# A perceiver block on eight cores: delta without the matrix of deviations, last turnings reordered, yT and x3 in halves, three output groups in the second layer's first phase

**Trace summary.** One profiled execution on the slowest core, in us unless ns is written; L12 is line 12 of the kernel. 1 busy time (PEld: TensorE's weight loads), 2 busy tenths in 40 slices (PEclk: granted clock), 3 DMA queues, 4 the chain that ended last, 5 costly groups with the idle time before them and its releaser, 6 DMA issues.

```text
span 97.7 us, 1788 instructions; the slowest of 8 cores (95.8 to 97.7 us)
## 1 busy us (share of the span) xinstructions
PE 86.4 (88%) x642; PEld 72.7 (74%) x643; DVE 64.1 (66%) x151; ACT 57.5 (59%) x137; POOL 37.4 (38%) x53
## 2 busy tenths in 40 slices
PE   4967698958999979999999998989989989999990
PEld 1227697937899969999879876554759777989980
DVE  1360285599896758799877626478899931685551
ACT  5200170855678699995999803449999811746530
POOL 3000565992522799992000430099750810000000
PEclk9999999999999999999999999999999999999999
DMA  2599989999999988810000000000000000000001
GB/s 46 71 276 299 320 249 331 352 341 320 229 359 320 146 46 182 296 54 7 0 0 0 0 0 0 0 0 0 0 7 0 3 0 0 0 7 0 0 0 54
DMA packets 4168, 10.54 MB, mean 108 GB/s; under 512 B 576, under 2 KB 1472, under 8 KB 3648
## 3 DMA queue, kind: packets, MB, share of 16 engines
q1 hardware_dynamic: 4160, 10.43, 38.4%
HBM read 10.30 MB, written 0.13 MB: 107 GB/s over the span
## 4 chain that ended last, share of the span: by engine, by line
PE 57%; DVE 22%; DMA 7%; issue 5%; ACT 4%; POOLq 1%; POOL 1%; SPq 0%; DVEq 0%; ACTq 0%
PE ps L410 20%; PE ps L703 7%; DMA wq<-in_wq 7%; DVE probs L1004 4%; DVE qk_lo L988 4%; PE ps L612 4%; PE ps L537 4%; PE ps L402 3%; DVE terms L1112 3%; PE ps L495 3%; PE ps L403 2%; DVE driven L1105 2%; PE ps L730 2%; PE ps L646 2%; DVE pT_lo L1011 1%
## 5 line engine op out<-in xcount | busy, mean ns | idle before, releaser
L764 ACT ACTIVATE probs<-ps,neg_max 128x257 f32<-128x257 f32 x16 | 7.7, 481 | 7.1 <-DVE neg_max L995 7.1
L1021 DVE SCALAR_TENSOR_TENSOR zT<-last_probs,rows,ps 128x256 f32<-128x256 f32 x16 | 7.0, 476 | 3.6 <-PE ps L410 3.6
L755 ACT CAST qk_hi<-ps 128x512 fp32r<-128x512 f32 x8 | 4.1, 604 | 7.2 <-PE ps L452 7.2
L703 PE MATMUL ps<-h,w 128*128 128x256 f32 x64 | 8.2, 284 | 0.1
L703 PEld LDWEIGHTS ps<-h,w 128*128 128x128 f32 x64 | 7.8, 188 | 0.5 <-DVE h L1152 0.3
L630 PE MATMUL ps<-driven,tri_b 128*128 128x256 f32 x32 | 7.5, 381 | 0.5 <-DVE driven L1105 0.5
L410 PE MATMUL ps<-pT_hi,ctx_hi 128*128 128x256 f32 x32 | 6.7, 291 | 1.1 <-issue 1.0
L1004 DVE TENSOR_SCALAR probs<-probs,inv_sum 128x257 f32<-128x257 f32 x16 | 7.4, 508 | 0.3
L410 PE MATMUL ps<-ctxT_hi,qk_hi 128*128 128x258 f32 x32 | 7.2, 306 | 0.3 <-DVE qk_lo L988 0.3
L630 PEld LDWEIGHTS ps<-driven,tri_b 128*128 128x128 f32 x32 | 5.9, 190 | 2.0 <-issue 1.3
L417 PE MATMUL ps<-idle 128*128 128x512 bf16 x18 | 6.1, 474 | 1.2 <-DVE idle L938 1.2
(11 more groups left out here) (166 smaller groups left out, 230.0 us busy)
## 6 DMA issues: line engine op xcount, KB each, us to landing
ctxT_raw<-in_ctxT SPq DMA_DIRECT2D x4, 258.0 KB, 10.2
wq<-in_wq SPq DMA_DIRECT2D x2, 512.0 KB, 7.8
wkT<-in_wk SPq DMA_DIRECT2D x2, 512.0 KB, 9.5
ctx_raw<-in_ctx SPq DMA_DIRECT2D x4, 256.0 KB, 11.0
wv<-in_wv SPq DMA_DIRECT2D x1, 1024.0 KB, 14.5
wo<-in_wo SPq DMA_DIRECT2D x1, 1024.0 KB, 17.4
k<-in_k SPq DMA_DIRECT2D x1, 1024.0 KB, 17.6
a_rows<-in_a_rows SPq DMA_DIRECT2D x1, 1024.0 KB, 10.6
```

The costliest lines, as they stand in the source:

```text
L703: return pe.matmul(bank(H2_BANK[i], 2 * P, j * 2 * P), w1[:, c, f:f + P], parts(h1, c), start=first, stop=(c == FC - 1), skip_group_check= ...
L764: last = act.activation(probs[u % PB][:, gi, 0:SK], bank(2 * (u % 2) + gi, SK), ACT.Exp, bias=neg_max[:, u % PB, gi:gi + 1], accum_out=row ...
L1021: last = dve.scalar_tensor_tensor(zT[:, c, half * H // 2:(half + 1) * H // 2, b * L:(b + 1) * L], last_probs[u % 2][:].rearrange("p (h q) ...
```

**Timings so far.**

- median of 3 runs: 99.52 us (99.07 to 99.56)
- profiled execution, its own time: 99.78 us
- its span on the slowest core (all: 95.8 to 97.7): 97.7 us
- PE, DVE, ACT, POOL busy: 88%, 66%, 59%, 38% of the span
- chain that ended last, by engine: PE 57%, DVE 22%, DMA 7%, issue 5%, ACT 4%
- granted TensorE clock, mean of the cores: 0.997 to 1.0

**Computes.**

```python
x = x + xattn(layernorm(x), ctx, ctx, ...)      # 16 heads of 64, 257 keys, biases, output projection
x = x + ssm(layernorm(x), ...)
x = x + ffn(layernorm(x), k0, k1, k2, s0, s1, s2)

def ssm(x, W_x, W_dt, b_dt, A_log, D, W_out, b_out):
    A = -exp(A_log)                              # 256 channels, 16 states
    delta, B, C = split(x @ W_x)                 # ranks 64, 16, 16
    delta = softplus(delta @ W_dt + b_dt)
    y = selective_scan(x, delta, A, B, C, D)     # 32 steps, by decays, cumulative sums and their inverses
    return y @ W_out + b_out

def ffn(x, k0, k1, k2, s0, s1, s2):              # weights are +1 or -1
    h = concatenate([x, -x])
    h = relu(s0 * (h @ sign(k0))) * 2            # 1024 features
    h = relu(s1 * (h @ sign(k1))) * 2            # 1024 features
    return s2 * (h @ sign(k2))                   # 256
```

**Modification.** Five parts. The matmul with `dev` and the operations that make `dev` (a ScalarE exponential, a VectorE multiply) go; VectorE now writes `steps`, the scaled matmul plus the bias, takes it both into the exponential and into the last maximum, and the cap of 30 moves from ahead of the exponential to the last operation. The turnings of the third partial sum move behind those of the last chunk's first three products. yT is collected in two banks and copied out in halves by ScalarE and VectorE. x3 is collected in two banks, and each half is released and split on its own. In the second layer three groups instead of two take part in the first phase; banks and waits move with them.

```diff
-            two(bank(6, D), lambda k: x1T[:, k, :], lambda k: wc[:, k, :], stop=False)
-            pe.wait_ge(sig["bdt_in"], 16)
-            pe.wait_ge(sig["dev_ready"], 1)
-            pe.matmul(bank(6, D), dev[:], bdt[:], start=False, stop=True).then_inc(sig["dt_summed"], 1)
+            two(bank(6, D), lambda k: x1T[:, k, :], lambda k: wc[:, k, :]).then_inc(sig["dt_summed"], 1)
...
             act.wait_ge(sig["ln2_ready"], 1)
-            act.activation(std2[:], lnv[:, 1:2], ACT.Exp, scale=0.5).then_inc(sig["std2_ready"], 1)
             act.activation(rstd[:, 1:2], lnv[:, 1:2], ACT.Exp, scale=-0.5).then_inc(sig["rstd2_ready"], 1)
-            act.wait_ge(sig["sp_min"], 1)
-            act.activation(sp[:], sp[:], ACT.Exp).then_inc(sig["sp_exp"], 1)
+            act.wait_ge(sig["sp_ready"], 1)
+            act.activation(sp[:], steps[:], ACT.Exp).then_inc(sig["sp_exp"], 1)
...
-            dve.wait_ge(sig["std2_ready"], 1)
-            dve.tensor_scalar(dev[:], ident, std2[:], None, ALU.mult).then_inc(sig["dev_ready"], 1)
...
+            dve.wait_ge(sig["bdt_in"], 16)
             dve.wait_ge(sig["dt_summed"], 1)
-            dve.tensor_scalar(sp[:], bank(6, D), rstd[:, 1:2], SP_CAP, ALU.mult, ALU.min).then_inc(sig["sp_min"], 1)
+            dve.scalar_tensor_tensor(steps[:], bank(6, D), rstd[:, 1:2], bdt[:], ALU.mult, ALU.add) \
+                .then_inc(sig["sp_ready"], 1)
...
             dve.wait_ge(sig["sp_ln"], 1)
-            dve.scalar_tensor_tensor(delta[:], bank(6, D), rstd[:, 1:2], sp[:], ALU.mult, ALU.max) \
+            dve.scalar_tensor_tensor(delta[:], sp[:], SP_CAP, steps[:], ALU.min, ALU.max) \
                 .then_inc(sig["delta_ready"], 1)
...
-        X2T = 2
+        Y, X2T = [0, 1], [2, 3]
-        H1_BANK, H2_BANK = [0, 1, 2, 3, 4], [5, 6, 7, 1, 2]
+        H1_BANK, H2_BANK = [0, 1, 2, 3, 4], [5, 6, 0, 1, 2]
...
                 for k in range(DC):
-                    pe.matmul(bank(0, P, k * P), diag_d[:, k, :], xn2T[:, k, :], start=(k == 0), stop=False,
+                    pe.matmul(bank(Y[k], P), diag_d[:, k, :], xn2T[:, k, :], start=True, stop=False,
...
-                    last = pe.matmul(bank(0, P, k * P), part[:, k * P:(k + 1) * P], ident, is_transpose=True,
+                    last = pe.matmul(bank(Y[k], P), part[:, k * P:(k + 1) * P], ident, is_transpose=True,
...
             turn_parts(1)
-            turn_parts(2)
             for n in range(NCH):
+                if n == NCH - 1:
+                    turn_parts(2)
...
-            act.copy(yT[:].rearrange("p c n -> p (c n)"), bank(0, D)).then_inc(sig["yT_ready"], 1)
-            act.wait_ge(sig["x2T_summed"], 1)
-            act.copy(x3[:, :, 0, :], bank(X2T, D).rearrange("p (c n) -> p c n", c=DC)).then_inc(sig["x3_hi"], 1)
+            act.copy(yT[:, 0, :], bank(Y[0], P)).then_inc(sig["yT_ready"], 1)
+            for c in range(DC):
+                act.wait_ge(sig["x2T_summed"], c + 1)
+                act.copy(x3[:, c, 0, :], bank(X2T[c], P)).then_inc(sig["x3_hi"], 1)
...
-            dve.wait_ge(sig["x3_hi"], 1)
-            dve.tensor_tensor(x3[:, :, 1, :], bank(X2T, D).rearrange("p (c n) -> p c n", c=DC),
-                              x3[:, :, 0, :].bitcast(F32), ALU.subtract).then_inc(sig["x3_lo"], 1)
+            dve.wait_ge(sig["y_turned"], 1)
+            dve.tensor_copy(yT[:, 1, :], bank(Y[1], P)).then_inc(sig["yT_half"], 1)
+            for c in range(DC):
+                dve.wait_ge(sig["x3_hi"], c + 1)
+                dve.tensor_tensor(x3[:, c, 1, :], bank(X2T[c], P), x3[:, c, 0, :].bitcast(F32), ALU.subtract) \
+                    .then_inc(sig["x3_lo"], 1)
...
             pe.wait_ge(sig["yT_ready"], 1)
+            pe.wait_ge(sig["yT_half"], 1)
             for c in range(DC):
                 for k in range(DC):
-                    last = pe.matmul(bank(X2T, P, c * P), wout_c[:, k, c * P:(c + 1) * P], yT[:, k, :], start=False,
+                    last = pe.matmul(bank(X2T[c], P), wout_c[:, k, c * P:(c + 1) * P], yT[:, k, :], start=False,
                                      stop=(k == DC - 1), skip_group_check=True)
-            last.then_inc(sig["x2T_summed"], 1)
+                last.then_inc(sig["x2T_summed"], 1)
...
-            pe.wait_ge(sig["x3_lo"], 1)
+            pe.wait_ge(sig["x3_lo"], DC)
...
-                for i in range(2):
+                for i in range(3):
                     for j in range(H2_GROUPS[i][1]):
                         last = second_layer(i, j, c, c == 0 and j == 0)
                     if c == FC - 1:
                         last.then_inc(sig["h_summed"], 1)
-            for i in range(2, len(H2_GROUPS)):
-                if i == 2:
-                    pe.wait_ge(sig["x2_ready"], 1)
+            for i in range(3, len(H2_GROUPS)):
...
             pe.wait_ge(sig["w2_ready"], 1)
+            pe.wait_ge(sig["x2_ready"], 1)
...
-                    last = pe.matmul(bank(0, D), h2[:, c, e, :], w2[:, c, :], start=(c == 0 and e == 0),
+                    last = pe.matmul(bank(7, D), h2[:, c, e, :], w2[:, c, :], start=(c == 0 and e == 0),
...
-            dve.scalar_tensor_tensor(y_out[:], bank(0, D), out_scale[:], x2[:], ALU.mult, ALU.add) \
+            dve.scalar_tensor_tensor(y_out[:], bank(7, D), out_scale[:], x2[:], ALU.mult, ALU.add) \
```

More of the change, by code:

```diff
@@ L59 @@
 scores_ready max_ready exp_done inv_ready probs_ready p_turned last_turned pT_hi pT_lo last_ready z_summed zT_ready
-o_summed oT_ready attn_summed x1_ready stats2_ready var2_ready ln2_ready std2_ready rstd2_ready xn2_ready x1_turned x1T2_ready dev_ready wxd_mean wxd_c_ready xn2_laid
-xn2_turned xn2T_ready dt_summed bc_summed bc_ready sp_min sp_exp sp_ln delta_ready du_ready rows_summed rows_ready first_logs last_logs skip_summed r_summed rT_ready
+o_summed oT_ready attn_summed x1_ready stats2_ready var2_ready ln2_ready rstd2_ready xn2_ready x1_turned x1T2_ready wxd_mean wxd_c_ready xn2_laid
+xn2_turned xn2T_ready dt_summed bc_summed bc_ready sp_ready sp_exp sp_ln delta_ready du_ready rows_summed rows_ready first_logs last_logs skip_summed r_summed rT_ready
 tri_b_ready ar_summed w_ready l_ready inv_w_ready driven_ready num_summed terms_ready term_ready part_ready
-x1c_ready y_turned yT_ready x2T_summed out_summed stats3_ready var3_ready x2_ready ln3_ready rstd3_ready x3_hi x3_lo
+x1c_ready y_turned yT_ready x2T_summed out_summed stats3_ready var3_ready x2_ready ln3_ready rstd3_ready x3_hi yT_half x3_lo
 sign_set sign_ready scale_a scale_b scale_ready out_scale_ready k0_diff w0_ready w1_act w1_pool w2_ready
@@ L139, in perceiver_block @@
         wxd_mean = sb("wxd_mean", [RANK, 1])
-        std2 = sb("std2", [P, 1])
         wout = sb("wout", [P, DC, D])
@@ L188, in perceiver_block @@
         r_rows = sb("r_rows", [P, D])
-        dev, x1T = in_probs([("dev", [P, P], F32), ("x1T", [P, DC, P], F32)])
+        x1T, steps = in_probs([("x1T", [P, DC, P], F32), ("steps", [P, D], F32)])
         bc = sb("bc", [P, 2 * NS])
@@ L675, in _ @@
             for c in range(DC):
-                pe.matmul(bank(X2T, P, c * P), x1c[:, c * P:(c + 1) * P], ident, start=(c == 0), stop=False,
+                pe.matmul(bank(X2T[c], P), x1c[:, c * P:(c + 1) * P], ident, start=True, stop=False,
                           skip_group_check=True)
```

**Forecast.** The prediction took the chain of waits through TensorE, or from one engine to the next, as the bound. It summed 0.4 + 0.75 + 0.28 + 0.1 = 1.5 us, 99.52 to 98.0 us, range 97.4 to 98.8.

**After the run.** New time over old: 0.9846, so faster.

The changed kernel takes 97.85 us (median of 6 runs, 97.58 to 98.16) against 99.35 us before; the ratio is 0.9846 with a 95% interval of [0.9819, 0.9872], so 1.5 us less (1.3 to 1.8). The profiled execution took 97.71 us, with a span of 95.9 us on its slowest core (all: 94.4 to 95.9) and a mean granted clock of 0.994 to 1.0.

A forecast was written before the change was run, and what follows sets the result against it.

The forecast's parts named there:

- Delta: At delta, the two fp32 passes of the matmul with deviations leave the chain, bias joins an existing VectorE operation: minus 0.4 us.
- Turnings: Last chunk: three of the last four products turned before GpSimd's partial sum, leaving six turnings behind it: minus 0.75 us.
- Halves: Copying yT and x3 in halves shortens the copies: about 0.08 us for yT and 0.2 for x3, 0.28 in the sum.
- Second layer: A third group fills TensorE's 0.33 us idle time, but three groups then come due together for VectorE: gain 0.1 us.
- The feared 4.88 us: Second layer's tail, strongest way to no gain: five groups take 4.88 us from about 90.8, end slips about 1.1, time 99.1.
- Its own 94.5: Estimated end of the last low part in the second layer's closing, about where it ended before (94.41).

**Why the total was right and two of its terms were not.**

The main cause of the 1.5 us: three pieces of waiting and work were taken off the chain of waits, each shown alone in the kernel before; with the third output group's cost taken off, they make 0.99 of it. On the way from x1 (the rows behind the attention) to y_out (the last addition), dropping the matmul with the deviations took away 0.42 us, the reordered turnings 0.48, the halves of yT and x3 0.32. The third output group cost 0.24. With all five parts and the tensors at their old places the way was 35.63 us against 36.62, minus 0.99, which is the sum of these four terms to a hundredth; in time that kernel stood at 0.9893 [0.9866, 0.9921] of before, 1.06 us less (0.8 to 1.3). The changed kernel itself, at 35.49, has 0.14 more behind x1 from tensors lying 32 bytes lower.

- *Delta, 0.4 us forecast, carried through to the end:* right. 5.30 us from x1 to the row sums became 4.88, and alone it brought 0.9934 [0.9910, 0.9959] in time, a figure that includes the moved tensors.
- *Turnings, 0.75 us forecast, since three of the last four products would be turned ahead of the partial sum:* mis-sized, 0.48 measured, with that part alone too (the products to the copy of yT, 6.27 us, became 5.80). The third product ends within a tenth of a microsecond of GpSimd's partial sum: the sum was there at 77.40 and the third product's weight loads began at 77.41. TensorE takes its work in order, so eight turnings were left instead of six. The Trainium skill ("TensorE: Matmul & The Clock Gate", Step-by-step: what each phase is for) says that matmuls stay in program order and only weight loads are pulled ahead; the trace agrees, as the partial sum's turnings, ready at 77.40, load from 77.58, behind the third product's. The forecast had the third product at 78.45 and the partial sum at 78.53, and counted the 0.08 us between them as enough for two turnings, which take about 0.25.
- *Halves, 0.28 us forecast:* right, 0.32. The yT part is 0.08 as forecast, and no more, because TensorE's own matmuls with x1c, the part of x1 that is added to x3, then end last (0.45 us from 78.50, with the copies done at 78.83); the x3 part is 0.24 instead of 0.2.
- *Second layer, 0.1 us of gain forecast, as the filled wait would mostly come back in the tail:* the mechanism was seen, its size was not, and the sign was wrong. Alone, the third group shortened the second layer by 0.48 us and lengthened the last layer by 0.72: 0.24 slower, ratio 1.0034 [1.0005, 1.0064]. In the changed kernel the way from x1 to y_out was 0.35 us shorter with that part undone, 35.14 us (97.72 us in the one execution on record, too little to show it in the time). The forecast let the closing of the groups run from 90.8 to 94.5 us, 3.7 us, for ten operations of VectorE of 0.3 to 0.4 us each; with the third group alone it took 3.98, of which VectorE was busy 3.34: between its operations it waited for ScalarE, whose turn it is on each group before the low part. The feared 4.88 us did not come. The forecast also left out that TensorE, which ran the last layer without a stop before, would now start its last pair only after the last low part. Its own 94.5, 0.09 later than the 94.41 of before, left no gain: the final addition began 0.65 us behind the last low part before and 0.60 with three groups.
- *Left out of the forecast:* removing the one-column tensor moved all tensors behind it by 32 bytes. Putting those 32 bytes back in the changed kernel lengthened its second layer from 7.45 to 7.69 us and shortened the last layer by 0.10. Two of the changed kernel's eight cores had no part in this: they took 7.66.

So the forecast's 98.0 us met 97.85 by luck in part: one term was 0.27 too large and another 0.34 too favourable, and the five parts without the moved tensors bring about 1.06 us instead of 1.5; the moved tensors, which the forecast did not know of (0.14 us behind x1), and a rest that stays open made up for it. What the traces show on all cores' median is 1.13 us behind x1, a little below the measured 1.3 to 1.8. Ahead of x1 the quickest core's stretch from the first attention result fell by 0.21 (31.13 to 30.92; 30.92 to 31.04 in the four kernels with the lower place, 31.11 to 31.14 in the six others), but the median of the eight cores went from 31.91 to 32.08. Whether this makes up the remaining 0.4 us is open: x1 comes a microsecond or more apart among the cores of one execution, and the slowest sets the time, so single profiles don't settle it.

**What to carry to other kernels.**

When work is put ahead of a late operand on an in-order engine, check that its own operands come earlier by more than that work takes; here 0.08 us were not enough for two turnings of 0.127. Filling an engine's wait by finishing more results at once moves the wait to whoever closes them: sum the closing chain at its alternating pace (3.98 us here), not at one engine's rate (3.34), and add what the next stage does behind the last result. The Trainium skill ("Perfetto Trace Analysis", Optimization Strategy) says to find the gaps on the engine in question and what blocks it; here the gap closed as intended (0.48 us) and a larger one opened in the next stage (0.72 us), so the stage behind has to be read as well.

**What the runs showed of the hardware.**

The place of a tensor changed the pace of unchanged matmuls. With every tensor behind one point moved and no instruction different, the second layer of the kernel before took 8.16 us at the old place, 8.24 at 32 bytes more, and at 32 bytes less 7.88 to 7.91 on three cores and 8.13 on five of the same execution, at a granted clock of 1.00 on all of them. Over all the kernels here, none of the 40 cores traced at the old place shows the quicker pace, and 23 of the 32 traced at the lower place do. Of 56 weight loads in a row, 6.69 us before became 6.42 to 6.44 in the quick case, 0.118 against 0.1135 us from one to the next. The Trainium skill ("SBUF — State Buffer", Operand start alignment) lets an fp32 operand start at any multiple of 4 bytes and adds that this is about legality, not speed; the three places here, all allowed by that rule, did differ in pace. What in the placement matters, and why cores at the same place differ, was not found: two places at multiples of 64 bytes gave the quickest and the slowest pace.
